# A recommendation tower on one core: a sixth picked field, dense rows as bf16 parts, and a new order of loads and copies at the start

## The chip, the cores and the metric

One core of one Trainium2 chip. The metric is the device time of one execution in microseconds: the median of three runs of the kernel before is 264.42 us (263.93 to 265.16).

## The reference

For 1024 samples, 26 rows of 32 numbers are looked up in 26 tables (1,000 to 125,000 rows), and a tower follows. Everything is float32.

```python
e = jnp.stack([tbl_0[ids[:, 0]], ..., tbl_25[ids[:, 25]]], axis=1)       # 1024 x 26 x 32
x1 = einsum('bik,bjk,hij->bhk', e, e, W1) + b1                           # h = 128
x2 = einsum('bik,bjk,hij->bhk', x1, e, W2) + b2
z = sum(concatenate([x1, x2], axis=1), axis=-1)                          # 1024 x 256
h = relu(concatenate([z, dense_ctx], axis=1) @ W_top1 + b_top1)          # 272 -> 512
h = relu(h @ W_top2 + b_top2)                                            # 512 -> 256
y = h @ W_top3                                                           # 256 -> 1
```

## The kernel before, in words

The kernel is written engine by engine: each of the five blocks (`block.sync`, `gpsimd`, `vector`, `tensor`, `scalar`) is one engine's program in its final order, and semaphores count what is done. No scheduler moves anything.

**Folding the weights.** Since z sums over k, x1 and x2 are not computed as such. W1 and W2 are multiplied out once into weights of pair products and of cubic moments (`cin`, `cubic_w`). VectorE symmetrises W1 (L334 to 353); TensorE transposes W2 (L574 to 578) and multiplies it with W1 (L585 to 590); ScalarE copies each result out of a PSUM bank; VectorE folds the cells (L369 to 396); TensorE transposes them (L632, L644) and ScalarE copies them into `cubic_w` (`drain_weights`, L807). A ring of four PSUM banks carries all of this and later the tiles: `ring_full` counts what TensorE has put in, `drained` what ScalarE has copied out.

**Tiles.** The batch runs in eight tiles of 128 samples, each in two halves of 16 blocks of 4 samples. Per tile:

- GpSimd gathers one field's rows per indirect DMA into `rows_e` (L302 to 311), 21 fields of 26, two tiles ahead.
- Five fields are *picked* instead. SyncE spreads a tile's ids over 125 partitions through DRAM (`spread_ids`, L243; six spreads one after another at L279, before the first tile's singles); VectorE compares them with row numbers (`one_hot`, L429, 8 operations); TensorE multiplies these one-hot matrices with the tables (`pick_rows`, L592, 40 matmuls of 96 columns into `hot_p`). The tables lie there as three bf16 parts side by side (`split_tables`, L416: three casts and two subtractions), and VectorE adds the three products (`add_parts`, L445).
- VectorE transposes the rows (`transpose_au`, `transpose_t`, L456) and makes the pair products (`product`, L465). ScalarE copies the rows into block diagonals (`diagonals_au`, 4 copies per half; `diagonals_t`, 4 copies; L745 to 756).
- TensorE multiplies both into moments (`moments`, L618, 64 matmuls per half in 6 ring banks); ScalarE copies those out (L766 to 778).
- The *singles* among them go through DRAM and back on SyncE (L283, 285, 286).
- TensorE sums the moments against the weights (`sums`, L652 to 657, 62 and 3 matmuls) and runs the tower of the tile before (`layer1` to `layer3`, L659 to 684).

In the steady loop (L696 to 704) TensorE does for tile k: first half, layer 1 of tile k-1, second half, layer 2, picks of tile k+1, sums, layer 3. ScalarE waits once, ahead of its first diagonals of tile 1, for all loads of the tower's weights (`mlp_in`, L824). `wt1`, `wt2` (512 KB) and the small ones are loaded on SyncE at L261 to 269. The 16 dense columns are transposed once into `dense_t` (L565 to 570) and multiplied in layer 1 as a float32 matmul over 128 rows, 112 of them zeros (L663); the zeros are set by the first two operations of VectorE (L321, 322).

`WARM_UP` (L221) counts matmuls of the identity with itself whose results nobody reads; they stand at three places in TensorE's head.

Of the kernel before, what the change touches and what calls it, by code (L numbers as in the profile page):

```python
# [6 lines left out]
I32 = mybir.dt.int32  # L7
# [6 lines left out]
def build_tower(nc, dense, ids, tables, w_top1, b_top1, w_top2, b_top2, w_top3, w1, b1, w2, b2, out, gram_rows):  # L14
# [5 lines left out]
    P = 128  # L20
# [15 lines left out]
    RUNS = [(17, 2, 1), (21, 3, 2)]  # L36
    PICKED = [f + step * i for f, n, step in RUNS for i in range(n)]
    NX, CH, PARTS = len(PICKED), 8, 3
    XP = tables[PICKED[0]].shape[0] // CH
    assert all(tables[f].shape[0] == XP * CH for f in PICKED) and XP <= P  # L40
    GATHERED_T = [f for f in range(T0, NF) if f not in PICKED]

# [31 lines left out]
    with ExitStack() as ctx:  # L74
# [17 lines left out]
        hot_at = (L1 + NC2 + GT) * P  # L92

        hot_rest = early[0:XP, hot_at:hot_at + NX * CH * P // 2].bitcast(BF16)
        assert hot_at + NX * CH * P // 2 >= NF * NF + 2 * NF * H
        pairs = sb("pairs", [P, UNITS, UB, RS])

        odd = pairs[:, UNITS // 2:].rearrange("p u b r -> p (u b r)")
        raw, left = odd[0:XP, 0:NX * CH * K], odd[0:XP, NX * CH * K:2 * NX * CH * K]
        ids_first = odd[0:XP, 2 * NX * CH * K:2 * NX * CH * K + 2 * NX * P]  # L100
        hot_first_at = 2 * NX * CH * K + 2 * NX * P
        hot_first = odd[0:XP, hot_first_at:hot_first_at + NX * CH * P // 2].bitcast(BF16)
        assert hot_first_at + NX * CH * P // 2 <= UNITS // 2 * UB * RS
        parts = sb("parts", [XP, NX * CH, PARTS * K], BF16)
        row_i = sb("row_i", [XP, CH], I32)
        row_f = sb("row_f", [XP, CH])
# [13 lines left out]
        wt1 = sb("wt1", [P, 3, N1])  # L120
# [3 lines left out]
        dense_t = sb("dense_t", [P, B])  # L124
# [5 lines left out]
        assert GT * N_AU <= (C1 + C2) * P  # L130
        y_sb = sb("y_sb", [1, 2, P])
# [118 lines left out]
        def _(sp):  # L250
# [30 lines left out]
            for k in range(TILES):  # L281
# [5 lines left out]
                if k:  # L287
                    store(k - 1)
# [579 lines left out]
```

## Time and profile before

| | |
|---|---|
| median of three runs | 264.42 us (263.93 to 265.16) |
| profiled execution | 263.77 us |
| its span | 261.9 us |
| TensorE, matmuls | 252.7 us, 96% of the span |
| TensorE, weight loads (beside matmuls) | 247.6 us, 95% |
| VectorE | 189.1 us, 72% |
| ScalarE | 173.7 us, 66% |
| GpSimd | 167.5 us, 64% |
| mean granted clock of TensorE | 0.987 |

The span runs from the first to the last instruction of the profiled execution; its own time is 1.9 us longer. The shares are averages over a start of some 45 us, eight tiles, and an end; what a part is worth is read in its own stretch.

### The profile page before, as it was taken

To read this page: it belongs to the slowest core of one execution; us is meant where nothing else is said; L and a number is where in the kernel's file an instruction comes from. 1 tells how busy PE (TensorE), PEld (TensorE's weight loads), DVE (VectorE), ACT (ScalarE), POOL (GpSimd) and SP (SyncE) were. 2 spreads that over 40 slices of the span, in tenths; PEclk is the share of its full clock that TensorE was granted. 3 is DMA by queue.
4 is the path that set the end of the run, shared out by engine and by line. 5 is a ranking of instruction groups with operands and counts; after the bars stand their busy time and mean duration, and the time that the engine had idled before them with its cause. 6 is when DMAs were issued, how large, how long until landed. Compare 5 with 4: busy or idle time off the path is not lost.

```text
span 261.9 us, 6156 instructions
## 1 busy us (share of the span) xinstructions
PE 252.7 (96%) x2532; PEld 247.6 (95%) x2532; DVE 189.1 (72%) x370; ACT 173.7 (66%) x398; POOL 167.5 (64%) x175
## 2 busy tenths in 40 slices
PE   7999994999899999999999999999999999999996
PEld 7989994999899999999999999999999999999995
DVE  7979899806997999089939992999299938970000
ACT  4687169368666776677667766776677667766413
POOL 4778877777777777777777777777777776000000
PEclk9999999589999999999999999999999999999999
DMA  7770001656200210021002100201011002000100
GB/s 197 261 179 11 10 13 27 95 106 109 55 15 13 40 16 14 16 39 15 13 15 41 14 15 13 36 18 17 13 29 25 15 13 38 7 0 3 21 7 0
DMA packets 17403, 10.35 MB, mean 40 GB/s; under 512 B 6665, under 2 KB 16848, under 8 KB 17248
## 3 DMA queue, kind: packets, MB, share of 16 engines
q1 hardware_dynamic: 10960, 7.14, 10.1%
q0 software_dynamic: 5376, 2.76, 8.7%
q8 instruction: 20, 0.33, 0.5%
q10 hardware_dynamic: 1040, 0.07, 0.3%
q14 instruction: 7, 0.06, 0.1%
HBM read 9.28 MB, written 0.68 MB: 38 GB/s over the span
## 4 chain that ended last, share of the span: by engine, by line
PE 92%; DMA 3%; ACT 2%; issue 2%; POOL 0%; SPq 0%; POOLq 0%
PE ring L618 38%; PE z_bank L652 19%; PE h_bank L675 6%; PE hot_p L603 5%; PE ring L588 3%; PE ring L663 3%; PE z_bank L542 3%; PE ring L644 3%; PE ring L667 3%; PE ring L665 3%; DMA gram_rows<-early 2%; PE ring L632 2%; PE h_bank L682 2%; ACT early L715 1%; PE ring L561 1%
## 5 line engine op out<-in xcount | busy, mean ns | idle before, releaser
L308 POOL DMA_INDIRECT rows_e<-in_tbl_dram,ids_all x168 | 166.7, 992 | 53.5 <-issue 50.6
L618 PEld LDWEIGHTS ring<-block_e,pairs 128*80 128x80 f32 (+1 forms) x1024 | 98.9, 177 | 5.3 <-issue 5.2
L618 PE MATMUL ring<-block_e,pairs 128*80 128x44 f32 (+1 forms) x1024 | 99.9, 265 | 3.7 <-issue 3.7
L465 DVE TENSOR_TENSOR pairs<-emb_p,emb_t 128x512 f32<-128x512 f32 (+1 forms) x48 | 63.2, 1345 | 0.3
L652 PE MATMUL z_bank<-early,cubic_w 128*128 128x128 f32 x496 | 57.2, 276 | 0.0
L652 PEld LDWEIGHTS z_bank<-early,cubic_w 128*128 128x128 f32 x496 | 56.0, 192 | 0.0
L766 ACT ACTIVATE early<-ring 128x432 f32<-128x432 f32 x64 | 33.9, 530 | 18.9 <-PE ring L618 17.8
L456 DVE STREAM_TRANSPOSE emb_t<-rows_e 128x256 f32<-128x256 f32 (+3 forms) x48 | 15.6, 350 | 39.7 <-DMA rows_e<-in_tbl_dram,ids_all 39.0
L749 ACT ACTIVATE block_e<-emb_t 32x256 f32<-32x256 f32 x64 | 42.0, 656 | 1.4
L772 ACT ACTIVATE early<-ring 64x160 f32<-64x160 f32 x64 | 19.0, 296 | 20.1 <-PE ring L618 19.7
L465 DVE TENSOR_TENSOR pairs<-hot_p,emb_t 128x800 f32<-128x800 f32 (+1 forms) x32 | 27.8, 912 | 0.3
L442 DVE TENSOR_SCALAR early<-cin,row_f 125x640 bf16<-125x640 f32 x48 | 24.3, 577 | 0.2
L756 ACT ACTIVATE block_e<-emb_t 32x160 f32<-32x160 f32 x32 | 15.5, 483 | 1.8 <-DVE emb_t L456 1.1
L675 PE MATMUL h_bank<-acts,wt 128*128 128x128 f32 x128 | 16.2, 280 | 0.0
L675 PEld LDWEIGHTS h_bank<-acts,wt 128*128 128x128 f32 x128 | 15.0, 192 | 0.0
L789 ACT ACTIVATE acts<-ring,bias 128x128 f32<-128x128 f32 x32 | 11.0, 365 | 5.1 <-PE ring L667 4.9
L776 ACT ACTIVATE early<-ring 16x320 f32<-16x320 f32 x32 | 13.7, 427 | 0.4
L782 ACT ACTIVATE z_sb<-z_bank,bias_z 128x128 f32<-128x128 f32 x8 | 2.9, 367 | 16.0 <-PE z_bank L656 16.0
L603 PE MATMUL hot_p<-parts,early 125*128 125x96 bf16 x280 | 13.1, 206 | 0.0
L663 PE MATMUL ring<-dense_t,wt 128*128 128x128 f32 x64 | 13.1, 286 | 0.0
L603 PEld LDWEIGHTS hot_p<-parts,early 125*128 125x128 bf16 x280 | 12.7, 98 | 0.1
L665 PE MATMUL ring<-z_sb,wt 128*128 128x128 f32 x64 | 12.4, 275 | 0.0
(90 smaller groups left out, 257.9 us busy)
## 6 DMA issues: line engine op xcount, KB each, us to landing
rows_e<-in_tbl_dram,ids_all POOLq DMA_INDIRECT x168, 2.4
cin<-gram_rows SPq DMA_DIRECT2D x6, 312.5 KB
early<-in_L_rec_W_dram SPq DMA_DIRECT2D x1, 1664.0 KB, 7.1
wt<-in_W_top_dram SPq DMA_DIRECT2D x2, 512.0 KB
gram_rows<-early SPq DMA_DIRECT2D x8, 80.0 KB
pairs<-in_tbl_dram SPq DMA_DIRECT2D x5, 125.0 KB
gram<-gram_rows SPq DMA_DIRECT2D x8, 56.0 KB
early<-in_L_rec_W_dram SPq DMA_DIRECT2D x1, 338.0 KB
```

Source lines behind the costliest of these rows:

```text
L308: nc.gpsimd.indirect_dma_start(out=rows_e[:, k % 2, f * K:(f + 1) * K], out_offset=None, in_=tables[f], in_offset=bass.IndirectOffsetOnAxi ...
L442: nc.vector.tensor_scalar(dst[:, c * NX * P:(c + 1) * NX * P], src[:, j * NX * P:(j + 1) * NX * P], row_f[:, c:c + 1], None, ALU.is_equal) ...
L465: nc.vector.tensor_tensor(dst, in0, in1, ALU.mult).then_inc(pairs_ready, 1)
L603: mm = nc.tensor.matmul(hot_p[:, x * PARTS * K:(x + 1) * PARTS * K], hot[:, (c * NX + x) * P:(c * NX + x + 1) * P], parts[:, x * CH + c, : ...
L618: mm = nc.tensor.matmul(bank[0:rows, to:to + Q * cols], pairs[:, u, b, r0:r0 + rows], view(block_flat[u], b * Q * QS + f0, [QS, Q], [1, co ...
L652: mm = nc.tensor.matmul(z2_bank[:, 0:P], cubic_w[:, c, :], rhs, start=(c == 0), stop=(c == NV - 1))
L663: nc.tensor.matmul(bank[:, 0:P], wt1[:, 2, cols], dense_t[:, batch(k)], start=True, stop=False)
L665: nc.tensor.matmul(bank[:, 0:P], wt1[:, 1, cols], z_sb[:, 1, :], start=False, stop=False)
L675: mm = nc.tensor.matmul(h2_bank[:, m * P:(m + 1) * P], wt2[:, c, m * P:(m + 1) * P], h1_sb[:, c, :], start=(c == 0), stop=(c == C1 - 1))
L749: nc.scalar.activation(view(block_flat[k % 2 * 2 + h][lanes], q * QS + 1, [Q * QS, UB], [GA, 2], [1, GA]), view(emb[lanes], h * UB, [1, UB ...
L766: nc.scalar.activation(view(m1, at, to, [P, L1], blocks), view(bank[:], 0, [L1, Q], [1, L1], [Q * L1, nb]), ACT.Copy).then_inc(drained, 1)
L772: nc.scalar.activation(view(m2[odd * N_AU:(odd + 1) * N_AU], at, to, [P, NC2], blocks), view(bank[low], odd, [L2, Q], [2, NC2], [Q * L2, n ...
```

## The change

It has five parts.

1. **A sixth picked field.** Field 19 (1250 rows, as ten chunks of 125) joins the picked ones: ten one-hot operations of 128 columns and ten matmuls more per tile, and one gather less. Its product has no room in `hot_p` and goes into `h2_bank`, which layers 2 and 3 use too; hence new waits in `pick_rows` and `layer3`. The tables stay float32 words. A part's bf16 value is the upper half of the word, read in place with a stride of two, and the split is two subtractions of 1600 columns.
2. **Dense rows as nine bf16 products.** Dense rows and their weights are each split into three bf16 parts. Five of the nine combinations are one matmul over 80 rows, four another; both are bf16 and replace the float32 matmul. VectorE splits the rows (`dense_rows_parts`, six operations, behind a wait for their load) and the weights (`dense_weights_left`, three operations after the ids of tile 1); TensorE repeats the weights by a matmul with copies of the identity and transposes 16 blocks; ScalarE makes two copies `dense_w` after tile 0.
3. **First diagonals ahead of copies.** In tile 0 ScalarE makes the first half's diagonals ahead of the last three copies of cubic weights, and the second half's behind them. The first half on TensorE waits for the first eight diagonals only. `init` is split into `ones(0)` and `ones(1)`.
4. **Ids spread tile by tile.** One spread per tile, behind that tile's singles, in place of six in a row.
5. **Loads.** W2 is the first load on ScalarE's queue, with the dense rows behind it; it was on SyncE's queue behind W1. `wt2` is loaded after tile 0's singles and after the two `dense_w` copies, since its buffer holds words of the dense weights until then. The warm-ups become (8, 2, 4, 10); the last ten stand after the sums of tile 0.

The diff, cut to its core:

```diff
-    RUNS = [(17, 2, 1), (21, 3, 2)]
+    RUNS = [(17, 2, 1), (21, 3, 2), (19, 1, 1)]
...
+    CHUNKS = [CH] * (NX - 1) + [CH_LAST]
...
+        w2_raw = cubic_w[:].rearrange("p v h -> p (v h)")[:, 0:NF * H]
...
-        parts = sb("parts", [XP, NX * CH, PARTS * K], BF16)
+        parts = sb("parts", [XP, PARTS, N_CHUNKS * K])
...
+        w_words = [wt2_flat[0:DR, i * N1:(i + 1) * N1] for i in range(2)]
+        w_words += [cin[0:DR, i * N1:(i + 1) * N1] for i in range(4, 6)]
...
-        WARM_UP = (8, 4, 12)
+        WARM_UP = (8, 2, 4, 10)
...
         def _(sp):
             sp.dma_start(ids_all[:], ids.rearrange("(t p) f -> p t f", p=P)).then_inc(ids_in, 16)
+            sp.dma_start(w_dense, w_top1[2 * P:2 * P + DC, :]).then_inc(w_dense_in, 16)
...
-            sp.dma_start(w2_raw, w2.rearrange("h i l -> h (i l)")).then_inc(w2_in, 16)
...
-            sp.wait_ge(padded, 2)
-            sp.dma_start(wt1[0:DC, 2, :], w_top1[2 * P:2 * P + DC, :]).then_inc(mlp_in, 16)
-            sp.dma_start(wt2[:], w_top2.rearrange("(c p) n -> p c n", p=P)).then_inc(mlp_in, 16)
...
-            for k in range(2, TILES):
-                spread_ids(sp, k, ids_rest[:, (k - 2) * NX * P:(k - 1) * NX * P])
...
+                if k == 0:
+                    sp.wait_ge(w_parts, 2)
+                    sp.dma_start(wt2[:], w_top2.rearrange("(c p) n -> p c n", p=P)).then_inc(mlp_in, 16)
+                if k + 2 < TILES:
+                    spread_ids(sp, k + 2, ids_rest[:, k * NX * P:(k + 1) * NX * P])
...
+                for j in range(PARTS - 1):
...
+                    nc.vector.tensor_tensor(parts[:, j + 1, :], parts[:, j, :], upper_part(j),
+                                            ALU.subtract).then_inc(split, 1)
...
+            dense_weights_left()
+            dve.wait_ge(hot_ready, 2 * N_HOT)
+            ones(1)
...
+                    if x == NX - 1:
+                        if k >= 2:
+                            pe.wait_ge(h2_ready, (k - 1) * C2)
+                        if k >= 3:
+                            pe.wait_ge(y_ready, k - 2)
+                    for c in range(CHUNKS[x]):
...
+                        mm = nc.tensor.matmul(picked_at(x), hot[:, at:at + P],
+                                              view(upper, (CHUNK0[x] + c) * K * 2 + BIG, [N_CHUNKS * K * 2, PARTS], [2, K]),
...
             def moments(k, h):
...
-                if h == 0:
-                    pe.wait_ge(diag_ready, k * DIAG + DIAG)
+                pe.wait_ge(diag_ready, 2 * Q if k == 0 and h == 0 else k * DIAG + DIAG)
...
-                    nc.tensor.matmul(bank[:, 0:P], wt1[:, 2, cols], dense_t[:, batch(k)], start=True, stop=False)
+                    for g in range(2):
+                        nc.tensor.matmul(bank[:, 0:P], dense_w[:, g, cols], dense_t[:, g, batch(k)],
+                                         start=(g == 0), stop=False)
...
             def layer3(k):
                 pe.wait_ge(h2_ready, k * C2 + C2)
+                pe.wait_ge(picked, min(k + 3, TILES) * N_RUNS)
...
             sums(0)
-            pe.wait_ge(init_ready, N_INIT + 1)
-            pe.wait_ge(mlp_in, 16 * 6)
+            warm_up(WARM_UP[3], ring_bank(F_T1)[:, 0:P])
+            pe.wait_ge(init_ready, 2 * N_INIT)
+            pe.wait_ge(mlp_in, 16 * 5)
...
         def _(act):
+            act.dma_start(w2_raw, w2.rearrange("h i l -> h (i l)")).then_inc(w2_in, 16)
             act.dma_start(dense_rows[:], dense.rearrange("(t p) c -> p t c", p=P)).then_inc(dense_in, 16)
...
+            act.wait_ge(w_left, 3)
+            for g in range(2):
+                nc.scalar.activation(dense_w[:, g, :], upper_half(w_words[1 + 2 * g], (1, N1)),
+                                     ACT.Copy).then_inc(w_parts, 1)
             act.wait_ge(bias_ready, 1)
-            act.wait_ge(mlp_in, 16 * 6)
+            act.wait_ge(mlp_in, 16 * 5)
```

How instructions move, in three places. First VectorE, from its first instruction to the start of the W1 chain. In the rows, `wt` stands for `wt1`, `wt2` and `wt3`, and `early` holds W1. Before:

```order
L321 MEMSET wt 128x512
L322 MEMSET dense_t 128x1024
L323 MEMSET block_e 128x1792
L319 CAST ids_f<-ids_all 128x16 [waits ids_in]
L319 CAST ids_f<-ids_all 128x24
L319 CAST row_f<-row_i 125x8 [waits row_ready]
L331 MEMSET block_e 128x1792
L319 COPY w_sym<-early 128x2x8 [waits b_in,w1_in]
```

With the change:

```order
L367 CAST row_f<-row_i 125x18 [waits row_ready]
L375 MEMSET cin 128x8x16 [waits dense_in]
L376 TENSOR_TENSOR z_sb<-dense_rows 128x128
L367 CAST cin<-dense_rows 128x8x3x16
L381 TENSOR_TENSOR z_sb<-z_sb 128x128 [waits dense_parts]
L367 CAST cin<-z_sb 128x8x3x16
L367 COPY cin<-z_sb 128x8x3x16 [waits dense_parts]
L413 TENSOR_SCALAR later<-row_f 80x1 [waits consts]
L413 TENSOR_SCALAR later<-row_f 80x1
L367 COPY acts<-ident 16x80 [waits ident_ready]
L417 MEMSET block_e 128x1792
L367 COPY pairs<-early 128x2x8 [waits b_in,w1_in]
```

The two memsets of `wt` and `dense_t` are gone. Between the row numbers and the second memset of `block_e` stand now a wait for the dense rows, the six operations that split them, and three that prepare the repeated weights.

Second ScalarE. From the first diagonals of tile 0 to its last ones, before:

```order
L749 ACTIVATE block_e<-emb_t 32x16x16 [waits emb_ready,init_ready]
L749 ACTIVATE block_e<-emb_t 32x16x16
L715 ACTIVATE cubic_w<-ring 128x512 [waits ring_full]
L749 ACTIVATE block_e<-emb_t 32x16x16 [waits emb_ready]
L749 ACTIVATE block_e<-emb_t 32x16x16
L715 ACTIVATE cubic_w<-ring 128x512 [waits ring_full]
L749 ACTIVATE block_e<-emb_t 32x16x16 [waits emb_ready]
L749 ACTIVATE block_e<-emb_t 32x16x16
L715 ACTIVATE cubic_w<-ring 128x512 [waits ring_full]
L749 ACTIVATE block_e<-emb_t 32x16x16 [waits emb_ready]
L749 ACTIVATE block_e<-emb_t 32x16x16
L715 ACTIVATE cubic_w<-ring 128x384 [waits ring_full]
```

From the first diagonals of tile 0, with the change:

```order
L853 ACTIVATE block_e<-emb_t 32x16x16 [waits emb_ready,init_ready]
L853 ACTIVATE block_e<-emb_t 32x16x16 x3
L818 ACTIVATE cubic_w<-ring 128x512 [waits ring_full]
L860 ACTIVATE block_e<-emb_t 32x16x10 [waits emb_ready]
L860 ACTIVATE block_e<-emb_t 32x16x10 x3
L818 ACTIVATE cubic_w<-ring 128x512 [waits ring_full] x2
L818 ACTIVATE cubic_w<-ring 128x384 [waits ring_full]
L853 ACTIVATE block_e<-emb_t 32x16x16 [waits emb_ready]
L853 ACTIVATE block_e<-emb_t 32x16x16 x3
```

And from the last copy of tile 0 into tile 1, with the change:

```order
L880 ACTIVATE early<-ring 16x4x10x8
L930 ACTIVATE dense_w<-wt 80x512 [waits w_left]
L930 ACTIVATE dense_w<-cin 80x512
L853 ACTIVATE block_e<-emb_t 32x16x16 [waits emb_ready,mlp_in,bias_ready]
L853 ACTIVATE block_e<-emb_t 32x16x16 x3
L853 ACTIVATE block_e<-emb_t 32x16x16 [waits emb_ready]
L853 ACTIVATE block_e<-emb_t 32x16x16 x3
L860 ACTIVATE block_e<-emb_t 32x16x10 [waits emb_ready]
L860 ACTIVATE block_e<-emb_t 32x16x10 x3
```

The diagonals of the first half and of the T fields (`32x16x10`) stand ahead of the last three copies now. Ahead of tile 1's diagonals stand the two `dense_w` copies, and the wait for `mlp_in` is still the first one's.

Third SyncE, from the ids' way to DRAM to the round trip of tile 0's singles. Before:

```order
L260 DMA gram_rows<-ids_t 40x128 [waits drained]
L261 DMA wt<-in_W_top_dram 128x2x512
L264 DMA wt<-in_W_top_dram 16x512 [waits padded]
L265 DMA wt<-in_W_top_dram 128x4x256
L267 DMA wt<-in_W_top_dram 128x2x1
L268 DMA bias<-in_b_top_dram 128x4x1
L269 DMA bias<-in_b_top_dram 128x2x1
L245 DMA cin<-gram_rows 125x5x128 [waits drained,ids_out]
L245 DMA cin<-gram_rows 125x5x128 x5
L283 DMA gram_rows<-early 16x10x128 [waits drained]
L285 DMA gram<-gram_rows 112x128 [waits gram_out]
L286 DMA gram<-gram_rows 48x128
```

With the change, up to the next tile's singles:

```order
L308 DMA gram_rows<-ids_t 48x128 [waits drained]
L309 DMA wt<-in_W_top_dram 128x2x512
L311 DMA wt<-in_W_top_dram 128x2x1
L312 DMA bias<-in_b_top_dram 128x4x1
L313 DMA bias<-in_b_top_dram 128x2x1
L323 DMA gram_rows<-early 16x10x128 [waits drained,ids_out]
L325 DMA gram<-gram_rows 112x128 [waits gram_out]
L326 DMA gram<-gram_rows 48x128
L330 DMA wt<-in_W_top_dram 128x4x256 [waits w_parts]
L293 DMA cin<-gram_rows 125x6x128
L323 DMA gram_rows<-early 16x10x128 [waits drained]
```

The load of `wt2` (`128x4x256`) has moved from ahead of the spreads to behind the singles of tile 0, with a wait for the `dense_w` copies; the spreads (`cin<-gram_rows`) stand one behind each tile's singles.

## Rows read from the trace of the kernel before

**Rows 1.** The page, part 1: busy us, share of the span, instructions.

```profile
PE 252.7 (96%) x2532; PEld 247.6 (95%) x2532; DVE 189.1 (72%) x370; ACT 173.7 (66%) x398; POOL 167.5 (64%) x175
```

**Rows 2.** The chain of waits: start us, us, what.

```profile
16.57 9.04 PE ring L588 x52
25.61 1.70 PE hot_p L603 x40
...
41.89 3.71 issue
45.60 15.22 PE ring L618 x128
...
71.28 5.95 PE ring L618 x64
...
89.37 6.99 PE z_bank L652 x62
```

**Rows 3.** Busy time by stretch, tile 0's matmuls and a later tile.

```profile
core 0: us, PE busy (x) PEld busy (x) DVE busy (x) ACT busy (x) POOL busy (x), PEclk, DMA share, GB/s
45.60:60.80 15.20, 15.20 (x132) 15.20 (x133) 5.71 (x15) 7.87 (x20) 11.55 (x12) 0.78 0.58 101
97.50:123.90 26.40, 26.40 (x282) 25.99 (x281) 19.42 (x36) 18.98 (x46) 20.00 (x22) 1.00 0.13 21
```

**Rows 4.** Waits of VectorE: tile line <- releaser, us, count, longest.

```profile
DVE emb_t L456 <- DMA rows_e<-in_tbl_dram,ids_all: 39.0, 9, 9.6
```

**Rows 5.** VectorE in order of time: start, us, operation, count, idle before.

```profile
4.86 1.55 DVE L331 MEMSET block_e<- 128x1792 f32 x1 [0.32 <-issue]
6.33 0.17 DVE L319 COPY w_sym<-early 128x16 f32<-128x16 f32 x1
...
9.63 4.04 DVE L442 TENSOR_SCALAR pairs<-pairs,row_f 125x640 bf16<-125x640 f32 x8 [0.57 <-ACT pairs L715]
...
16.74 0.98 DVE L319 CAST parts<-pairs 125x1280 bf16<-125x1280 f32 x1
...
17.76 1.49 DVE L421 TENSOR_TENSOR pairs<-pairs,parts 125x1280 f32<-125x1280 f32 x1
...
22.41 0.22 DVE L319 COPY cin<-cin 128x64 f32<-128x64 f32 x1
...
30.49 0.77 DVE L456 STREAM_TRANSPOSE emb_t<-rows_e 128x256 f32<-128x256 f32 x2 [0.70 <-DMA rows_e<-in_tbl_dram,ids_all]
```

**Rows 6.** DMA: one issue, its load, queues in 2.4:2.8 and in 4.2:8.7.

```profile
0.74 0.47 ACTq L711 DMA_DIRECT2D dense_rows<-in_dense_ctx_dram  x1
...
dense_rows<-in_dense_ctx_dram ACTq DMA_DIRECT2D x1, 64.0 KB, 3.3
...
q1 hardware_dynamic: 440, 0.05, 89.2%
q10 hardware_dynamic: 291, 0.02, 50.0%
...
q1 hardware_dynamic: 377, 1.68, 104.7%
```

**Rows 7.** VectorE and ScalarE in order of time, around tiles 0 and 1.

```profile
46.11 1.37 DVE L319 COPY block_e<-hot_p 32x160 f32<-32x160 f32 x4
...
61.67 0.43 ACT L776 ACTIVATE early<-ring 16x320 f32<-16x320 f32 x1
62.12 5.42 ACT L749 ACTIVATE block_e<-emb_t 32x256 f32<-32x256 f32 x8
68.59 1.99 ACT L756 ACTIVATE block_e<-emb_t 32x160 f32<-32x160 f32 x4 [1.05 <-DVE emb_t L456]
```

**Rows 8.** SyncE's issues in order of time, from 240 us on.

```profile
245.33 0.32 SPq L283 DMA_DIRECT2D gram_rows<-early  x1
247.44 0.30 SPq L285 DMA_DIRECT2D gram<-gram_rows  x1
247.79 0.43 SPq L286 DMA_DIRECT2D gram<-gram_rows  x1
```

More of the change, by code:

```diff
@@ L32, in build_tower, with hot_at @@
     assert NF == 2 * GA + GT and K == 32 and H == P
-    RUNS = [(17, 2, 1), (21, 3, 2)]
+    RUNS = [(17, 2, 1), (21, 3, 2), (19, 1, 1)]
     PICKED = [f + step * i for f, n, step in RUNS for i in range(n)]
-    NX, CH, PARTS = len(PICKED), 8, 3
+    NX, CH, CH_LAST, PARTS = len(PICKED), 8, 10, 3
+    CHUNKS = [CH] * (NX - 1) + [CH_LAST]
     XP = tables[PICKED[0]].shape[0] // CH
-    assert all(tables[f].shape[0] == XP * CH for f in PICKED) and XP <= P
+    assert all(tables[f].shape[0] == XP * n for f, n in zip(PICKED, CHUNKS)) and XP <= P
+    CHUNK0 = [x * CH for x in range(NX)]
+    N_CHUNKS = sum(CHUNKS)
+    HOTS = N_CHUNKS * P
+    def hot_at(x, c):
+        return (c * (NX - 1) + x if x < NX - 1 else CH * (NX - 1) + c) * P
     GATHERED_T = [f for f in range(T0, NF) if f not in PICKED]
+    DG = 5
+    DR = DG * DC
     def n_pairs(n):
@@ L147, in view, with upper_half, upper_part @@
             return bass.AP(base.tensor, base.offset + off, [list(base.ap[0])] + [list(d) for d in dims])
+        HIGH = 1
+        def upper_half(words, *dims):
+            return view(words.bitcast(BF16), HIGH, *[[2 * step, n] for step, n in dims])
+        upper = parts[:].rearrange("p j r -> p (j r)").bitcast(BF16)
+        BIG = 1
+        def upper_part(j):
+            return view(upper, j * N_CHUNKS * K * 2 + BIG, [2, N_CHUNKS * K])
         pairs_flat = [pairs[:, u].rearrange("p b r -> p (b r)") for u in range(UNITS)]
@@ L328, in _ @@
                 x += n
-            dve.wait_ge(row_ready, 1)
+            dve.wait_ge(row_ready, 2)
             copy(row_f[:], row_i[:], consts)
+            dense_rows_parts()
+            dve.wait_ge(consts, N_CONSTS)
+            for c, row in enumerate((3 * DC, DC)):
+                nc.vector.tensor_scalar(later[:, c:c + 1], row_f[0:DR, 0:1], float(row * CH), -1.0, ALU.is_ge,
+                                        ALU.mult).then_inc(w_ready, 1)
+            dve.wait_ge(ident_ready, 1)
+            copy(view(w_repeat, 0, [DC, DG], [1, DC]), view(ident[0:DC, :], 0, [0, DG], [1, DC]), w_ready)
             nc.vector.memset(block_e[:, 1], 0.0).then_inc(zeroed, 1)
@@ L522, in _ @@
             one_hot(0)
-            init()
+            ones(0)
             cells_unused()
```

187 lines of the change are left out of this document (110 added, 77 removed).

## The prediction

> **What bounds the kernel now.** I read the page first, then the chain of waits, then the clock by stretch, then each engine's order of time around the two places where the chain leaves TensorE. TensorE is busy for 252.7 of 261.9 us [rows 1], so everything else matters only where it makes TensorE stop or slow down. The reader should see three stages in the chain [rows 2]. First a head: from 16.57 us on TensorE folds weights, and this ends at 41.89. Then it stands still for 3.71 us, and the 128 matmul passes of tile 0 take 15.22 us from 45.60 to 60.82, where two such halves take 2 x 5.95 = 11.9 us later on. The clock explains that: 0.78 of full in this stretch, so half speed (1.2 of 2.4 GHz) for part of it, and 1.00 in a later tile [rows 3]. So the pause cost 3.7 us itself and 3.3 us behind it. From 71.28 us on, tiles follow each other without a hole, 26.4 us each, with TensorE busy for all 26.40 [rows 3]. There the vector engine waits 39.0 us for gathered rows in 9 waits [rows 4]: a fetch less per tile, or two microseconds more of vector work, is covered by that.
>
> So the change is worth what it does to two times: E, the end of tile 0's matmuls (60.82), and T, the start of tile 1's (71.28); E to T is 10.5 us now.
>
> **The head.** Vector work up to the first transposes of tile 0, which start at 30.49 [rows 5]. The two memsets at the very start go, but there the engine waits for the ids anyway. New is a wait for the dense rows, which move in the ACT queue from the first place to one behind W2's 1.66 MB; behind it stand, in order, all of the engine's table and weight work. Dense rows landed 3.3 us after their issue, and W2 occupied its queue from 4.2 to 8.7, 4.5 us [rows 6]. Its issue was at 0.74 [rows 6]; 0.74 + 3.3 + 4.5 = 8.5; I take 8.7 us (4.9 if W2 didn't hold them up, 9.5 with the later issue). From there, in order: six operations that split the dense rows (128 to 384 elements, about 0.35 each between the 0.17 of a 16-element copy and the 0.98 of a 1280-element cast): 2.2, from 1.4 to 4; three tiny ones 0.4; the memset 1.55; the W1 chain 6.33 to 9.06, 2.7; eight one-hots 4.04 and ten new ones of 128 elements, 1.7 (0.9 at the cost of the smallest operations, 4.6 at that of 640); ones and cleared cells 13.67 to 16.74, 3.1; the split, now two subtractions of 1600 elements instead of five passes: 2 x 1.49 x 1600/1280 = 3.8 instead of 5.7; the fold 22.41 to 29.79, 7.4 [all rows 5]. 8.7 + 26.9 = **35.6 us** instead of 30.5.
>
> Tile 0's products then end 17.0 us later (30.49 to 47.48) [rows 5, 7], plus 0.3 for a third reduction: 52.9. TensorE needs them for the second half of tile 0, which takes 6.0 us.
>
> TensorE's own head: it waits for the dense parts too (8.7 + 2.2 = 10.9), transposes 16 blocks of them instead of 8, and then W2. From W2's landing to the start of the cubic matmuls it was 16.57 - 8.7 = 7.9 us; with eight transposes and two drains more I put 2.2 on top, an estimate: 10.9 + 7.9 + 2.2 = 21. Then 9.04, fifty picks at 1.70/40 = 42.5 ns (2.1) and 14.6 as now [rows 2]: 46.7. The first half needs the diagonals of the first unit and of the T fields, now ahead of the last three copies: about 45.7, before TensorE is there. **The pause of 3.71 us goes**, and with it the slow stretch; the first half runs 46.7 to 52.9, the second to **E = 58.9**. If vector work is over 1 us later than I sum, the pause comes back here.
>
> While ids and dense rows were both under way, their queues moved 440 and 291 packets in 0.4 us, side by side; while W2's big packets moved, no packet of the gathers did [rows 6]. The Trainium skill, "DMA: Bandwidth & Descriptors" (Queues, rings and completion order), says that an engine switches between queues packet by packet. By that rule the ids, issued together with W2, alternate with its few long packets and arrive up to 4.5 us later. The gathers of tile 0 would land by 35.0, still before 35.6, and TensorE's head would end 0.5 us later: E would be 59.4 by the rule, and is 58.9 by the rows.
>
> **From E to T.** Before, ScalarE went from tile 0's last copy (E + 1.3) straight into tile 1's diagonals, 5.42 + 1.99 us [rows 7]. Now it first waits for all five loads of the tower's weights, and one of them, wt2, is issued late: its buffer holds the words of the dense weights until then. On SyncE wt2 stands behind tile 0's round trip of the singles (2.9 us from 245.33 to 248.22 [rows 8]). Its own 512 KB: 2.1 us as the round trip's first leg [rows 8], plus 1.4 at W2's pace (1.68 MB in 4.5 us, 373 GB/s [rows 6]), 3.6 with its small pieces; bounds 2.1 and 4.7. Behind the waiting ScalarE stand the 12 diagonals of tile 1, and TensorE waits for all 12. T = E + 1.3 + 2.9 + 3.6 + 7.4 + 0.2 = **E + 15.4** (13.9 to 16.5). TensorE itself has only picks 2.1, sums 7.7 [rows 2] and the ten new warm-ups, 2.2: it is done at E + 12.0 and stands still for 3.4 us. Vector work is no later: 52.9, one-hots 5.7, the left parts of the dense weights 2.0 (three of 512 elements), ones 1.8 (of the 3.1 above), and about 10 of a tile's 17.3 to the first half's products, 72.4 or E + 13.5. T = 58.9 + 15.4 = 74.3, against 71.28: **+3.0 us**.
>
> **The clock.** The one pause of this length that the trace shows, 3.71 us, was followed by half speed [rows 3]. The nearest row says that 3.4 us does it too. It cost 3.3 us; part of the slow time may fall into the pause itself. Bounds 0 and 3.4; I take **+2.6**.
>
> **The tiles.** Per tile a dense product of f32 (2 passes of 6.99/62 = 0.113 us) becomes two of bf16 (42.5 ns x 128/96 = 57 ns each): 4 x 0.112 = 0.45 less, 8 times, -3.6 (0 if bf16 came at the f32 pace). Ten picks more: +0.43, six times after T, +2.6. Together **-1.0**. The new waits are covered. The last picks wait for ScalarE's two copies of the layer behind (0.9 us), while forty picks (1.70) come first. The last layer waits for the reductions after the picks, which run during 7 us of sums. The spreads of ids, one after each round trip, are wanted over 10 us later, and SyncE has only the output behind them. Gathers are one fewer per tile. Vector work rises 2 us per tile into the 39.0 us of waits [rows 4].
>
> **The picks' operand.** The parts are now read as the upper halves of f32 words, every second bf16. No row shows that. By the rows it lies between the 42.5 ns of the packed picks and the f32 pace, 85 ns for 96 columns; I take 42.5, the same form of instruction. The Trainium skill, "SBUF — State Buffer" (the note under Door 1: The DMA port swizzle), has accesses that fall into the same 16-byte line run at full bandwidth, by which these terms stay as they are.
>
> **Sum.** 263.77 (the profiled execution, span 261.9) + 3.0 + 2.6 - 1.0 = **268.4 us**. The median of the three runs is 264.42, 0.65 higher; the same sum from there is 269.0, inside the range.
>
> **Rivals.**
> 1. The clock stays at full speed through the pause (the warm-ups leave it 0.3 us shorter than the one that cost): 265.8 us. For it speaks only that 0.3 us. Chance 0.25.
> 2. Faster: the head shortens enough. Each microsecond that tile 0 ends earlier is one off the total, since T follows E. The mechanism is the vector stage: dense rows at 4.9 instead of 8.7 bring 35.6 to 31.8; TensorE then bounds E, W2 being there early, at about 54. T = 69.4, 1.9 earlier, and 1.0 in the tiles, clock kept: **260.9 us**. It decides from E below 55.3. For it: the split really loses a pass, and the gap before tile 0 goes. Against it: one queue, W2 first. Chance 0.17.
> 3. In between, E about 56.5 with the clock kept: 263.5, no change. Chance 0.12.
> 4. Every second element read at the f32 pace: 50 x 42.5 ns = 2.1 us a tile, about +17: 285 us. Chance 0.04, left out of the range.
>
> That leaves **0.42** for the forecast, whose own range is 266.5 to 271. The range of 8 in 10 is **262.0 to 270.5**: it leaves out rival 4, the upper end of the forecast (0.06) and the lower part of rival 2 (0.09). A measurement of this kernel tells about 0.5%, 1.3 us, from no change. Faster by more: rival 2, 0.17. Same: rival 3 and the lower edge of rival 1, 0.14. Slower: the rest, 0.69.
>
> **What would show it.** In the profile after: no pause of TensorE before tile 0, and tile 0 in about 12 us; the first vector transposes near 35.6 and a wait for the dense rows until 8.7; a pause of about 3.4 us before tile 1, with ScalarE waiting on the load of wt2 and its eight diagonals starting at E + 8; a granted clock below 1 behind it; tiles of 26.3 to 26.4 us. I am wrong if tile 1 starts before 71 us, if ScalarE starts its diagonals at once, or if fifty picks take over 2.3 us.

## The result, and the profile after

The changed kernel takes 278.22 us (median of four runs, 275.85 to 278.68), the kernel before 264.79 beside it: 1.0465 times as long, 95% interval 1.0417 to 1.0513. Slower was forecast, at 268.4; the time lies 7.7 us above the upper end of the range. The profiled execution is 278.68 us with a span of 276.8, that is 14.9 us more than the profiled execution before. Times are medians of all executions; in runs 1, 5, 6, 7 and 9 below one execution is over 1.5% above the fastest, and without it their medians are 268.64, 273.59, 266.37, 263.75 and 270.00.

The chain of waits of the changed kernel (start us, us, what), cut to the places that answer to [rows 2]:

```profile
0.74 8.46 DMA ids_all<-in_ids_dram
...
11.01 5.41 PE ring L642 x24
...
18.33 3.58 PE ring L655 x16
...
27.34 9.04 PE ring L675 x52
...
57.12 8.16 PE ring L713 x88
65.29 1.74 PE hot_p L698 x40
...
77.35 3.73 issue
81.07 10.71 PE ring L713 x64
...
112.28 6.03 PE ring L713 x64
```

The chain now begins with the load of the ids, which lands at 9.20 us. The cubic matmuls (L675, L588 before) start 10.8 us later than before. Tile 0 ends at E = 65.29 (60.82 before), without a pause ahead of it. Then come a pause of 3.73 us and T = 81.07 (71.28 before), and the first 64 matmuls of tile 1 take 10.71 us where [rows 2] have 5.95. From there on the tiles follow without a hole.

Busy time by stretch, in the columns of [rows 3]: two stretches of the head, then the start of tile 1.

```profile
10.00:15.00 5.00, 5.00 (x24) 4.78 (x24) 4.47 (x29) 1.12 (x3) 3.78 (x5) 0.50 0.70 192
15.00:20.00 5.00, 5.00 (x18) 3.00 (x18) 4.15 (x15) 2.13 (x4) 4.09 (x4) 0.50 0.38 92
...
81.00:92.00 11.00, 10.93 (x68) 10.96 (x69) 10.84 (x31) 3.95 (x11) 8.50 (x9) 0.55 0.10 15
```

The granted clock is half (0.50) in the head from 10 to 20 us and close to it behind the pause. VectorE and ScalarE in order of time show what they waited for:

```profile
9.23 0.36 DVE L367 CAST ids_f<-ids_all 128x16 f32<-128x16 int32 x3 [6.49 <-DMA ids_all<-in_ids_dram]
...
10.21 0.17 DVE L375 MEMSET cin<- 128x128 f32 x1 [0.53 <-DMA dense_rows<-in_dense_ctx_dram]
...
73.45 5.42 ACT L853 ACTIVATE block_e<-emb_t 32x256 f32<-32x256 f32 x8 [5.71 <-DMA wt<-in_W_top_dram]
```

VectorE converts the ids at 9.23; before, the second memset of [rows 5], which stands behind that, began at 4.86. And ScalarE does wait for `wt2`, 5.71 us long, with its diagonals of tile 1 starting at E + 8.2.

The account of the 14.9 us, by places: E is 4.5 later; E to T is 15.8 instead of 10.5, 5.3 more; the 64 matmuls behind the pause 4.8 more; the rest of the tiles 0.4 more.

### The profile page after: what moved, and what is told of

The parts are those of the page before. It is cut to its first block, busy times and chain, and to the rows that moved or that the text cites. A ratio compares the mean times of both kernels' runs of the same rounds, so it can differ in the third digit from the quotient of the medians.

```text
span 276.8 us, 6459 instructions
## 1 busy us (share of the span) xinstructions
PE 263.8 (95%) x2626; PEld 256.1 (93%) x2626; DVE 206.2 (74%) x470; ACT 175.8 (64%) x403; POOL 160.4 (58%) x168
## 4 chain that ended last, share of the span: by engine, by line
PE 88%; ACT 6%; DMA 3%; issue 2%; DVE 0%
PE ring L713 35%; PE z_bank L747 20%; PE h_bank L774 5%; PE hot_p L698 5%; PE ring L675 3%; PE ring L764 3%; DMA ids_all<-in_ids_dram 3%; PE ring L766 3%; PE ring L642 2%; ACT block_e L853 2%; PE h_bank L783 2%; PE ring L739 1%; PE ring L761 1%; PE ring L655 1%; PE h_bank L698 1%
## 5 line engine op out<-in xcount | busy, mean ns | idle before, releaser
L356 POOL DMA_INDIRECT rows_e<-in_tbl_dram,ids_all x160 | 159.5, 997 | 56.3 <-issue 48.4
L713 PEld LDWEIGHTS ring<-block_e,pairs 128*80 128x80 f32 (+1 forms) x1024 | 100.4, 178 | 5.6 <-issue 5.2
L713 PE MATMUL ring<-block_e,pairs 128*80 128x44 f32 (+1 forms) x1024 | 101.5, 267 | 3.9 <-issue 3.7
L521 DVE TENSOR_SCALAR cin<-cin,row_f 125x128 bf16<-125x128 f32 (+1 forms) x108 | 35.7, 414 | 0.2
L529 DVE TENSOR_REDUCE rows_e<-hot_p 128x64 f32<-128x192 f32 (+1 forms) x16 | 5.8, 405 | 24.5 <-PE h_bank L698 24.5
L764 PE MATMUL ring<-z_sb,wt 128*128 128x128 f32 x64 | 14.0, 301 | 0.0
L698 PE MATMUL hot_p<-parts,cin 125*128 125x96 bf16 x280 | 13.3, 203 | 0.0
L698 PEld LDWEIGHTS hot_p<-parts,cin 125*128 125x128 bf16 x280 | 12.9, 95 | 0.1
```

Of the source, the lines that this page charges most:

```text
L356: nc.gpsimd.indirect_dma_start(out=rows_e[:, k % 2, f * K:(f + 1) * K], out_offset=None, in_=tables[f], in_offset=bass.IndirectOffsetOnAxi ...
L521: nc.vector.tensor_scalar(dst[:, at:at + n * P], src[:, (j * NX + x) * P:(j * NX + x + n) * P], row_f[:, row + c:row + c + 1], None, ALU.i ...
L698: mm = nc.tensor.matmul(picked_at(x), hot[:, at:at + P], view(upper, (CHUNK0[x] + c) * K * 2 + BIG, [N_CHUNKS * K * 2, PARTS], [2, K]), st ...
L713: mm = nc.tensor.matmul(bank[0:rows, to:to + Q * cols], pairs[:, u, b, r0:r0 + rows], view(block_flat[u], b * Q * QS + f0, [QS, Q], [1, co ...
L764: nc.tensor.matmul(bank[:, 0:P], wt1[:, 1, cols], z_sb[:, 1, :], start=False, stop=False)
```

## The experiments

Each edit is to the changed kernel unless it says otherwise. The time is the median, and the three columns ahead of it are read in the one profiled execution; the kernel before took 265.0 to 265.4 us beside them.

| run | cubic matmuls start | T | 64 matmuls from T | time |
|---|---|---|---|---|
| changed kernel | 27.34 | 81.07 | 10.71 | 278.22 |
| 1: W2 behind the ids | 16.84 | 70.63 | 10.34 | 269.53 |
| 2: 24 warm-ups ahead of the ids | 23.32 | 77.73 | 8.22 | 273.53 |
| 3: `wt2` not waited for | 27.24 | 77.27 | 5.97 | 270.04 |
| 4: 1 and 3 together | 17.05 | 67.90 | 6.08 | 262.38 |
| 7: 4 without the ten warm-ups | 16.99 | 69.19 | 7.69 | 263.81 |
| 8: 4 with five picked fields | 16.36 | 70.95 | 10.15 | 266.96 |
| 9: dense rows ahead of W2 | 19.20 | 73.00 | 10.14 | 270.36 |
| 10: a small load ahead of W2 | 25.39 | 79.22 | 10.50 | 276.38 |
| 11: 9 and 3 together | 20.03 | 70.05 | 5.97 | 262.57 |
| 12: 26 warm-ups ahead of tile 1 | 27.21 | 81.22 | 6.08 | 274.12 |

**1. W2 back behind the ids.**

```diff
-            act.dma_start(w2_raw, w2.rearrange("h i l -> h (i l)")).then_inc(w2_in, 16)
+            sp.dma_start(w2_raw, w2.rearrange("h i l -> h (i l)")).then_inc(w2_in, 16)
```

The new line stands on SyncE behind the load of the second bias.

> The changed kernel with W2's load back on SyncE's queue behind W1 and the biases. Theory (the ids): with W2 beside them the ids landed at 9.20 us instead of 4.2, TensorE stood still for 4.4 us before them, and its granted clock was 0.50 from 10 to 20 us. Now the ids land near 4.2 us, the clock stays at 1.00, the cubic matmuls start at 17.5 to 18.5 us (27.34 with the change as it is), tile 0 ends at 55.4 to 56.5 (65.3), and the time falls by 9 to 10 us to 268 to 270 us, the pause before tile 1 being left as it is. Rival (the work): the longer head is the added work on TensorE and ScalarE (16 transposes, the repeated weights, six copies), whatever the ids do: the cubic matmuls start at 23 us or later and the time stays above 274 us.

Measured 269.53 us, as expected. The chain:

```profile
16.84 9.04 PE ring L676 x52
...
46.63 8.18 PE ring L714 x88
...
59.22 3.77 DMA wt<-in_W_top_dram
...
70.63 10.34 PE ring L714 x64
```

The cubic matmuls start as early as before the change, though all the added dense work stands ahead of them. The rival is out: the longer head is the loads' order, and the dense parts are hidden there. In part they stand where warm-ups stood: behind the ids the kernel before has 32 such passes, the change 12, and 24 of them took 2.68 us. Run 1 moves W2 away from the ids and from the dense rows at once; runs 9 and 10 take the two apart. The load of `wt2`, 3.77 us, is on the chain.

**2. TensorE kept busy until the ids come.**

```diff
-        WARM_UP = (8, 2, 4, 10)
+        WARM_UP = (24, 2, 4, 10)
```

> The changed kernel with 24 warm-up matmuls instead of 8 ahead of the ids, and nothing else. Theory: of the head's 10.8 us (cubic matmuls at 27.34 instead of 16.57) about 6 are the half clock behind TensorE's wait for the ids, and 5 the wait itself. The ids still land at about 9.2 us, the clock is now 1.00 from 10 to 20 us, the cubic matmuls start at 21 to 22 us, and the time falls by 5 to 6 us to 272.5 to 273.5 us. Rival (only the delay): the copies on ScalarE set the pace, not TensorE's clock; then the cubic matmuls start at 26 us or later and the time stays within 1.5 us of 278.

Measured 273.53 us, and the ids still land at 9.3. TensorE in order of time, VectorE in order of time, and busy time by stretch in the columns of [rows 3]:

```profile
1.52 8.30 PE L623 MATMUL z_bank<-ident 128*128 128x128 f32 x48 [1.52 <-POOL ident L344]
...
23.32 9.04 PE L675 MATMUL ring<-pairs,early 128*128 128x224 f32 x52 [0.63 <-ACT early L818]
```

```profile
9.31 0.37 DVE L367 CAST ids_f<-ids_all 128x16 f32<-128x16 int32 x3 [6.57 <-DMA ids_all<-in_ids_dram]
```

```profile
10.00:15.00 5.00, 5.00 (x33) 3.67 (x33) 4.41 (x28) 2.38 (x5) 3.78 (x5) 0.90 0.68 194
15.00:20.00 5.00, 5.00 (x37) 4.72 (x34) 5.00 (x17) 4.06 (x6) 3.98 (x4) 0.76 0.44 96
```

The cubic matmuls start at 23.32, 4.0 us earlier than in the changed kernel, not the 5.3 to 6.3 expected: the 48 passes ended at 9.82, a little behind the ids, and the clock was 0.90 and 0.76 in the two stretches where it had been 0.50. So of the 10.8 us at least 4.0 are half clock that goes when TensorE is kept busy through the wait. It doesn't go altogether, though TensorE never stood still here; why is open. In this run the pause before tile 1 was longer (4.39) and the slow stretch behind it shorter (8.22).

**3. `wt2` waited for only where it is used.**

```diff
-                    sp.dma_start(wt2[:], w_top2.rearrange("(c p) n -> p c n", p=P)).then_inc(mlp_in, 16)
+                    sp.dma_start(wt2[:], w_top2.rearrange("(c p) n -> p c n", p=P)).then_inc(wt2_in, 16)
...
             def layer2(k):
+                if k == 0:
+                    pe.wait_ge(wt2_in, 16)
...
-            pe.wait_ge(mlp_in, 16 * 5)
+            pe.wait_ge(mlp_in, 16 * 4)
...
-            act.wait_ge(mlp_in, 16 * 5)
+            act.wait_ge(mlp_in, 16 * 4)
```

> The changed kernel with a semaphore of its own for wt2: TensorE waits for it ahead of layer 2 of tile 0, ScalarE and tile 1's moments no longer wait for it. Theory: the wait of ScalarE for wt2 (5.7 us) makes the pause of 3.73 us before tile 1, and the pause makes the half clock behind it (64 matmuls in 10.71 us instead of 6.0). Now tile 1 starts where the warm-ups end, at 77.4 us instead of 81.07, at a clock of 1.00, and the time falls by 8 to 8.7 us to about 270 us. Rival (the products): VectorE's first products of tile 1 were done at 76.9, so if ScalarE's earlier copies slow them, or the first matmuls wait for the diagonals all the same, the pause stays over 1 us, the half clock with it, and the time stays above 274 us.

Measured 270.04 us (269.61 to 270.38). The chain, from the warm-ups on:

```profile
75.04 2.23 PE ring L624 x20
77.27 5.97 PE ring L714 x64
```

No pause, full clock. The wait that the load's lateness put on ScalarE cost 3.8 + 4.7 us, and nothing needed it: layer 2 finds `wt2` there.

**4. Both edits.**

> Both edits together: W2 behind the ids on SyncE's queue, and wt2 not waited for before layer 2. Theory: the two places are independent and add up: tile 0 ends at about 56, tile 1 starts 12 us later at 68, the clock is 1.00 from the start of the head on, and the time is 278.2 - 9.5 - 8.4 = about 260.3 us, faster than the kernel before by 1.6%. Rival (VectorE): with TensorE 9.5 us earlier VectorE's products bound both places; each pause of over 3 us brings the half clock back, and the time is 264 us or more.

Measured 262.38 us (260.88 to 264.11), 0.9897 of the kernel before (0.9865 to 0.9930): this version beats both, the kernel before by 1.0%. It is 2 us over the sum; its profiled execution, 260.88 us, is the fastest of ten. TensorE in order of time:

```profile
64.70 2.40 PE L625 MATMUL ring<-ident 128*128 128x128 f32 x20
67.90 6.08 PE L715 MATMUL ring<-block_e,pairs 128*128 128x108 f32 x64 [0.80 <-DVE pairs L547]
```

TensorE waits for VectorE's products, as the rival had it, but for 0.8 us and not 3. VectorE works without a hole from tile 0's products to these, and the rows it starts on at 57.6 had landed at 56.6 only: GpSimd's 36th gather goes out at 54.14.

**5. The kernel before, with W2 first.**

```diff
-            sp.dma_start(w2_raw, w2.rearrange("h i l -> h (i l)")).then_inc(w2_in, 16)
...
+            act.dma_start(w2_raw, w2.rearrange("h i l -> h (i l)")).then_inc(w2_in, 16)
             act.dma_start(dense_rows[:], dense.rearrange("(t p) c -> p t c", p=P)).then_inc(dense_in, 16)
```

> The kernel before with one part of the change alone: W2 first on ScalarE's queue, the dense rows behind it. Theory (the ids): they land at about 9.2 us instead of 4.2, and everything that stands on them moves by about 5 us: VectorE's first transposes (30.49), tile 0, and above all the gathers of tile 1, whose arrival (61.0) set VectorE's start of tile 1. Tile 1 starts at 76 us instead of 71.28, and the time is 269 to 271 us; up to 275 if a pause before tile 1 brings half clock with it. Rival (slack): TensorE had 3.71 us to spare before tile 0, and W2 lands as early as before, so the delay is mostly absorbed and the time stays within 1.5 us of 265.

Measured 273.68 us: one part of the change alone, and 8.5 us slower than the kernel before. Within the wider bound, but not by the place that was expected:

```profile
51.16 3.78 issue
54.94 16.75 PE ring L617 x128
```

The slack before tile 0 didn't absorb it, since VectorE was as late as TensorE: the pause is 3.78 us as before, and tile 0 took 16.75 us. So T, 81.21, followed from E, 71.69; VectorE had its gathered rows at 66.86.

**6. The kernel before, with the diagonals in the new order.**

```diff
-            for i in range(4):
-                h, first = divmod(i * 2, Q)
-                diagonals_au(0, h, range(first, first + 2))
-                drain_weights(F_M0 - 4 + i)
-            diagonals_t(0)
+            diagonals_au(0, 0, range(Q))
+            drain_weights(F_M0 - 4)
+            diagonals_t(0)
+            for n in range(F_M0 - 3, F_M0):
+                drain_weights(n)
+            diagonals_au(0, 1, range(Q))
```

> The kernel before with another part of the change alone: ScalarE makes the first half's diagonals ahead of the last three copies of weights, the second half's behind them, and tile 0's first half waits for eight diagonals. Theory (the gathers): the pause of 3.71 us before tile 0 goes and tile 0 ends near 54 us instead of 60.82, but tile 1 can't start before its gathered rows, which still land at 61 us and need 10.2 us of VectorE: tile 1 starts at 71 us as before, behind a pause of 5 to 7 us that brings half clock with it. The time is 265 to 270 us, no gain. Rival (the head): the 3.71 us and the 3.3 us of half clock behind them come off the time, 258 to 259 us.

Measured 266.39 us, 1.0045 (0.9997 to 1.0092). The profiled execution is 3.3 us above that median, so only its places are read:

```profile
62.65 0.77 DVE L456 STREAM_TRANSPOSE emb_t<-rows_e 128x256 f32<-128x256 f32 x2 [8.83 <-DMA rows_e<-in_tbl_dram,ids_all]
...
70.76 0.80 PE L654 MATMUL z_bank<-gram,gram_w 112*128 112x128 f32 x2 [6.14 <-DMA gram<-gram_rows]
...
72.57 10.54 PE L617 MATMUL ring<-block_e,pairs 128*128 128x108 f32 x64 [0.58 <-DVE pairs L465]
```

The pause before tile 0 is gone, tile 0 ends at 55.7, and nothing comes off the time: VectorE waits 8.83 us for tile 1's rows, T is no earlier (72.57, before 71.28), and in this execution the slow stretch has moved behind it. TensorE's own wait there, 6.14 us, is for tile 0's singles, which SyncE sends only behind the six spreads of ids; VectorE's products come 0.58 us after it. So two chains end almost together ahead of T, and this part of the change can only pay together with fewer gathers and with the spreads out of the singles' way (parts 1 and 4). Neither was taken alone.

**7. Version 4 without the ten warm-ups.**

```diff
-            warm_up(WARM_UP[3], ring_bank(F_T1)[:, 0:P])
+            ring_bank(F_T1)
```

> The version with W2 behind the ids and wt2 not waited for (262.4 us), without the ten warm-up matmuls ahead of tile 1. Theory: TensorE is done at 64.7 us and waits for VectorE's products until 67.9; this pause of 3.2 us is of the length of those that half clock followed (3.71, 3.73), so the 64 matmuls behind it take 8 to 10.7 us instead of 6.1 and the time is 264.5 to 267 us. Rival: a pause of 3.2 us leaves the clock at 1.00 and the warm-ups are worth nothing: 262.4 us, within 0.7.

Measured 263.81 us, under the expected range and 1.4 over version 4, which is within the scatter of the two (260.88 to 264.11 there). TensorE's row:

```profile
69.19 7.69 PE L715 MATMUL ring<-block_e,pairs 128*128 128x108 f32 x64 [3.46 <-DVE pairs L547]
```

A pause of 3.46 us was followed by 7.69 us for the 64 matmuls, 1.6 more than in version 4, not the 4 to 5 of most other pauses. T is 1.29 later than there as well, but so is VectorE's work all the way from tile 0, which the warm-ups don't touch.

**8. Version 4 with five picked fields.**

```diff
-    RUNS = [(17, 2, 1), (21, 3, 2), (19, 1, 1)]
+    RUNS = [(17, 2, 1), (21, 2, 2), (25, 1, 1)]
-    NX, CH, CH_LAST, PARTS = len(PICKED), 8, 10, 3
+    NX, CH, CH_LAST, PARTS = len(PICKED), 8, 8, 3
```

> The version with W2 behind the ids and wt2 not waited for (262.4 us), with five picked fields instead of six: field 19 is gathered again, 21 gathers a tile, forty picks and 16 one-hot operations. Theory: TensorE's tiles become 0.45 us shorter (26.1 us), but GpSimd's gathers, 1.25 us each, take 26.25 us a tile and land 1.25 us later for tile 1, so tile 1 starts at 68 to 69.5 us and later tiles wait for rows: what TensorE saves (3 us over the tiles) is given back, and the time is 261 to 263.5 us, no difference. Rival (TensorE alone counts): 259.4 us.

Measured 266.96 us: 4.6 slower than with six, where I had expected no difference.

```profile
70.95 10.15 PE L715 MATMUL ring<-block_e,pairs 128*128 128x108 f32 x64 [4.20 <-DVE pairs L547]
```

T is 3.05 us later: VectorE stands still for 2.88 us ahead of tile 1's rows, where the profile names no releaser, and for 1.04 us more, where it names the gathered rows. The pause of 4.20 us that this makes is followed by half clock, 4.1 more. The tiles are 0.44 us shorter each (26.10 from start to start, 26.54 with six). So the sixth field pays, through the gathers of tile 1.

**9. Dense rows ahead of W2.**

```diff
-            act.dma_start(w2_raw, w2.rearrange("h i l -> h (i l)")).then_inc(w2_in, 16)
             act.dma_start(dense_rows[:], dense.rearrange("(t p) c -> p t c", p=P)).then_inc(dense_in, 16)
+            act.dma_start(w2_raw, w2.rearrange("h i l -> h (i l)")).then_inc(w2_in, 16)
```

> The changed kernel with the two loads on ScalarE's queue exchanged: dense rows first, W2 behind them. Theory (sharing): the ids stand on another queue, SyncE's, and are late because W2's packets move beside theirs, wherever W2 stands on its own queue; so the dense rows land near 4 us instead of 10.1, but the ids still land at 8.5 to 9.2 us, the granted clock is 0.50 behind TensorE's wait, the cubic matmuls start at 26.5 to 27.5 and the time is 276 to 279 us. Rival (order on one queue): what costs is that the dense rows stand behind W2 and VectorE's work behind them; then the cubic matmuls start 4 us or more earlier and the time is 274 us or less.

Measured 270.36 us. My theory fell: the ids landed in time (VectorE converts them at 4.02) though W2 stayed on the other queue. The DMA view of 2.4 to 4.2 us, packets and MB by queue (q1 is SyncE's, q10 ScalarE's), of the changed kernel:

```profile
q10 hardware_dynamic: 36, 0.48, 67.7%
q1 hardware_dynamic: 37, 0.00, 2.8%
```

and with the dense rows ahead, from 2.0 to 3.4 us:

```profile
q10 hardware_dynamic: 1044, 0.21, 104.7%
q1 hardware_dynamic: 990, 0.13, 64.4%
```

The packets of the two queues come out nearly one to one in both. That suggested that what matters is what stands on the other side of the turn: a packet of W2 is 13 KB (0.48 MB in 36), one of the dense rows is small, and the ids came through beside the second. Run 10 puts this to the test.

The cubic matmuls still start 2.4 us later than in run 1. Of this, 1.4 are the 16 transposes of the dense parts, 3.32 us instead of 1.94, at a clock of 0.67 from 10 to 15 us although TensorE was busy throughout. W1, on the ids' queue, is slow beside W2 too: it landed 8.0 us after its issue (3.3 in run 1).

**10. A load of few packets ahead of W2.** The dense weights (16 rows) move from SyncE's queue to the head of ScalarE's; the dense rows stay behind W2.

```diff
-            sp.dma_start(w_dense, w_top1[2 * P:2 * P + DC, :]).then_inc(w_dense_in, 16)
+            act.dma_start(w_dense, w_top1[2 * P:2 * P + DC, :]).then_inc(w_dense_in, 16)
             act.dma_start(w2_raw, w2.rearrange("h i l -> h (i l)")).then_inc(w2_in, 16)
```

> The changed kernel with the load of the dense weights (16 rows of 2 KB) moved from SyncE's queue to ScalarE's, ahead of W2; the dense rows stay behind W2. With the dense rows ahead of W2 the ids had landed in time, against the theory. New theory (packet for packet): queues take turns by packets, 36 of W2 to 37 of the ids in 1.8 us with the change as it is, 1044 to 990 where the dense rows stand ahead of W2; the 1024 small packets of the dense rows had kept W2's large ones (13 KB) away until the ids were through. Sixteen rows don't: the ids land at 8 to 9.2 us, the cubic matmuls start at 26 to 27.5, and the time is 275 to 279 us. Rival (a late start): W2's issue 0.45 us later is enough, whatever stands ahead of it: the ids land by 4.5 us, and the time is 267 to 271 us.

Measured 276.38 us, the time of the new theory, by another way. VectorE in order of time:

```profile
3.43 0.37 DVE L366 CAST ids_f<-ids_all 128x16 f32<-128x16 int32 x3 [0.69 <-DMA ids_all<-in_ids_dram]
...
12.71 0.17 DVE L374 MEMSET cin<- 128x128 f32 x1 [8.82 <-DMA dense_rows<-in_dense_ctx_dram]
```

The ids were early, at 3.4 us, so the rival was right about them: issued 0.49 us later, W2 doesn't meet them (from 2.0 to 2.8 us the ids' queue moved 945 packets, W2's 32; in the changed kernel W2's moved 14 from 1 to 2 us and the ids' none), and no shield of many packets is needed. But now the dense rows, behind W2 on its queue, land at 12.7; VectorE stands for 8.82 us, TensorE for 5.09 ahead of the repeated weights, and the clock falls to 0.51 there. So W2's first place has two victims, the ids beside it and the dense rows behind it, and either alone makes a long head: here the dense rows (cubic matmuls at 25.39), in run 5 the ids (25.84, before 16.57).

**11. Dense rows ahead of W2, and `wt2` not waited for.** The edits of 9 and 3.

> The changed kernel with the dense rows ahead of W2 on ScalarE's queue, and wt2 not waited for before layer 2. Theory: as with W2 on SyncE's queue (262.4 us) tile 1 is bound by VectorE's and GpSimd's work, not by TensorE's head, so the 2.4 us by which the cubic matmuls start later (19.2 against 16.84) are hidden: tile 1 starts at 68 to 69 us and the time is 261.5 to 264 us. Rival: the head shows through, tile 1 starts 2.4 us later, and the time is 264.5 us or more.

Measured 262.57 us (262.16 to 262.89), 0.9883 of the kernel before (0.9807 to 0.9959): the time that was expected. The place was the rival's: T is 70.05, not 68 to 69, and 2.15 later than in version 4. TensorE runs through from tile 0's picks to T here, and VectorE's products were ready at 69.7 only, so the later head does show through in the profiled executions (262.89 and 260.88 us). By the medians, 262.57 and 262.38, no difference can be told from version 4, so W2 may keep ScalarE's queue.

**12. TensorE kept busy through the pause before tile 1.**

```diff
-        WARM_UP = (8, 2, 4, 10)
+        WARM_UP = (8, 2, 4, 26)
```

> The changed kernel with 26 warm-up matmuls instead of 10 ahead of tile 1, and nothing else: the wait for wt2 stays, but TensorE is busy until about 80.9 us. Theory: the half clock at the start of tile 1 (64 matmuls in 10.71 us instead of 6.0) comes from the 3.73 us without work, not from the wait as such. Tile 1 still starts at 81 us, its first 64 matmuls take 6.0 to 6.5 us, and the time falls by 4.2 to 4.7 us to 273.5 to 274. Rival: the half clock comes with something else in this stretch (the load of wt2, the diagonals), stays, and the time is within 1 us of 278.2.

Measured 274.12 us (273.89 to 274.45).

```profile
74.98 5.81 PE ring L623 x52
81.22 6.08 PE ring L713 x64
```

The wait for `wt2` stands as it did, T is the same, and the half clock is gone: it came from the time without work, and it was worth 4.1 us of the median.

## Why the prediction was wrong

**What held.** The pause before tile 0 went. ScalarE waits for `wt2` and T = E + 15.8 (E + 15.4 in the prediction); the pause is 3.73 us (3.4). Half clock follows it. Dense rows wait behind W2, and the strided parts are read at full pace: 40 picks take 1.74 us, 43.5 ns each, against 1.70 [rows 2]; rival 4 is out. The rivals with the clock kept (1 to 3) are out as well: the first 64 matmuls of tile 1 took 10.71 us.

**The step that failed is TensorE's own head**, "10.9 + 7.9 + 2.2 = 21. Then 9.04, fifty picks ... 46.7". The cubic matmuls started at 27.34, the first half at 53.0 and E was 65.29 instead of 58.9: 6.4 of the 10.3 us by which the forecast was short (the clock before tile 1 makes 2.2, the tiles 1.4, E to T 0.4). The vector sum was short too, with first transposes at 40.38 and not 35.6, but that follows: VectorE waits there for ScalarE's copies of the late cubic results (2.20 and 1.89 us). Two things were missing in TensorE's head.

First, the ids. The text took from the rows that ids and dense rows move side by side, and that W2 holds the gathers away, and then let the ids land in time. The rows of W2 came from a stretch in which the ids had long landed; no row showed the two together, and the bound from the other side (the ids as late as W2's 4.5 us) stood only in the sentence on the Trainium skill, "DMA: Bandwidth & Descriptors" (Queues, rings and completion order). The trace agrees with that rule, 36 packets to 37. The delay, put there at up to 4.5 us, was 5.4 (8.5 us from issue to landing instead of 3.1). Even there the text priced it at 0.5 us for TensorE, as if only the dense parts bound its head. With the ids in time the sum fails as well: in run 10 the dense rows, taken at 8.7, came at 12.7, and the cubic matmuls started at 25.39 instead of 21.

Second, the clock. A wait of 4.4 us for the ids is longer than the one in [rows 2] that half clock followed, and the prediction applied that reading to the pause before tile 1 and not to the head. In run 2, with the ids as late but the clock at 0.90 and 0.76, the cubic matmuls start at 23.32, 2.3 us from the sum.

That the sum comes so near there is in part luck, since one of its terms was too large. The 7.9 us counted from W2's landing at 8.7, but that load was issued at 2.80 and took 7.1, so it landed at 9.9; and 24 passes of warm-up stood in those 7.9 us (2.68 us), of which the change keeps eight. From the repeated weights to the cubic matmuls run 1 takes 8.55 us (8.29 to 16.84) where the sum has 10.1.

**Mis-sized terms.** The clock before tile 1 was +2.6 with an upper bound of 3.4; it was 4.8. The bound came from tile 0's excess of 3.3 us [rows 2]; the slow stretches in these runs add from 1.6 to 4.8 us behind pauses of 3.5 to 4.4, so one row was no bound. The tiles were -1.0 and came to +0.4: the picks cost 0.47 us a tile more (0.43 in the sum), but the dense products save 0.29 a tile instead of 0.45. The bf16 pair takes 0.11 us, as computed; the float32 pair behind it takes 0.28 instead of 0.22.

**What the profile before held and the prediction passed over.** VectorE's 39.0 us of waits for rows [rows 4] were read as room for more vector work. The largest, 9.6, is the one ahead of tile 1. The chain before passed there through tile 0's singles as well, whose way to DRAM took 6.16 us behind the six spreads (2.1 in a later tile [rows 8]):

```profile
62.12 6.16 DMA gram_rows<-early
68.66 1.86 DMA gram<-gram_rows
71.28 5.95 PE ring L618 x64
```

Run 6 shows that these two hold T where it was when the head alone is shorter. That is why the sixth field, counted as +2.6 us, gains 4.6 in run 8.

**What stays open.** Which pause brings how long a slow stretch (7.69 us behind 3.46, 8.22 behind 4.39, 10.71 behind 3.73); and why the clock was below 1 from 10 to 15 us in runs 2, 9 and 11 (0.90, 0.67 and 0.50), with TensorE busy throughout. So it isn't shown that all of the head's half clock comes from the wait.

## What to carry to other kernels

Before a large load is moved to the front of another queue, list every small load that is in flight at the same moment, beside it as much as behind it: each turn costs the small one a large packet, and a row of a time when the two were apart is no evidence that they don't meet. When TensorE is the bound, price every wait of some microseconds, in the head too, as the wait and the slow stretch behind it; work that nobody reads is cheap there. And a load that comes late should be waited for where it is used, since an early wait holds everything that is queued behind it.

## What the runs showed of the hardware

The clock column doesn't always show a slow stretch. In run 5 it stands at 1.00 from 10 to 20 us, while 20 matmuls took 4.56 us there, 228 ns each, as in the changed kernel at a column of 0.50 (24 in 5.41, 225 ns each), and 2.38 us in the kernel before; two of the four executions of run 3 have a mean clock of 1.00, two of 0.975, at the same time within 0.8 us. The duration of a known group of matmuls is the safer reading. A pair of float32 matmuls behind a bf16 pair took 0.28 us instead of 0.22. And in run 10, where W2 was issued 0.49 us later and behind 16 rows, the ids came through ahead of it.
